# Causal attention scores: from six bf16 terms per head to three fp32r row groups of two heads, with PSUM banks shared out by consumer

## The chip, the cores and the metric

One core of a Trainium2 chip runs the program once per launch. The metric is the device time of that launch in microseconds, the median over executions of the same program. The reference's inputs are fp32, and so are its outputs.

## What is computed

A macaron block: half a local-attention FFN layer stack, then causal attention, then the same layer stack again. Only the middle part matters here:

```python
x = x + _L0_attn_ref(_layernorm(x, axis=-1), W_dq, W_uq, W_dkv, W_uk, W_uv, W_o)
...
c_q = x @ W_dq                       # 2 x 2048 tokens, 256 -> 64
Q = (c_q @ W_uq).reshape(B, S, 16, 16)
c_kv = x @ W_dkv
K = (c_kv @ W_uk).reshape(B, S, 16, 16)
V = (c_kv @ W_uv).reshape(B, S, 16, 16)
scores = einsum('bqhd,bkhd->bhqk', Q, K) / sqrt(16)
attn = softmax(where(causal, scores, -inf))
out = einsum('bhqk,bkhd->bqhd', attn, V) @ W_o
```

Batch 2, 2048 tokens, 16 heads of 16 channels. The scores are large, so they are computed to about fp32 precision from parts of lower precision.

## The kernel before

The program is written by hand for five engine queues that meet at a barrier after each phase (`plan`, line 350): load, norm, two layers, join, norm, causal, norm, two layers, join, store. Only `causal` and the first `join` are touched.

**Units and slots.** `causal` (PE line 925, ACT 1253, DVE 1581, POOL 1799, SP 619) works through 8 units: a batch times a group of 4 heads (`HG`). A unit is worked on in two slots. In the first its queries, keys and values are made and the maximum of each query's scores is found, chunk by chunk; in the second the scores are computed again with keys on the partitions, the maxima already taken off, and go through exp and the product with the values. A slot does the second half of unit u and the first half of unit u+1. So there is a prologue (first half of unit 0), a first slot, six middle slots, a last slot (second half of unit 7 alone), and an end.

**A slot** has 40 steps: query blocks of 512 (`qb` 0 to 3), and for each the key tiles of 128 up to the diagonal (4, 8, 12, 16). In each step PE issues `scores` for heads 0 and 1, `scores` for heads 2 and 3, and `values` of the step before; ACT takes the exp of two heads (line 1293). `slot_plan` (line 370) writes PE's order out: it spreads the items of the next unit over the steps by its own costs for PE and DVE. All engines follow that order. The items are:

- `project` (8 per slot): PE makes Q, K, V of 256 tokens into bank 7; ACT rounds them to bf16 (line 1271) and copies V (1274), DVE takes the rest off (1596). Every second one DVE also makes the middle and low bf16 parts and lays six products' worth of rows out in `STG` (lines 1600 to 1616).
- `turn` (16): eight PE transposes (line 968) of two heads' rows into bank 7; ACT copies them to `QT` or `KTc` (1279).
- `chunk` (160): scores of 128 queries of one head against 512 keys or fewer, over 96 rows (`KS` = 6 terms x 16), a second matmul for the mask on the diagonal, into bank 4 or 5 in turns; DVE takes the maximum (`reduce_max`, line 1621) and frees the bank.
- `split` and `maxima` (4 each): DVE joins the maxima and splits them into three bf16 parts (1625 to 1637), PE turns them into bank 7 (991), ACT copies (1284), and SP sends them to rows 96 to 107 of `QT` by four DMAs (627).
- `flip`, `norm`, `out` (4, 4, 8): the tail of a query block: PE turns the sums, DVE takes reciprocals (1644, 1646), PE turns those, DVE multiplies (1648), PE multiplies by W_o, DVE adds to `XB` (1655), all through bank 7.

**Banks.** Scores use banks 0 to 3, one for each head; chunks banks 4 and 5; values bank 6; everything else bank 7, one use at a time (`take_shared`, line 942, waits until the use before was taken out).

**Join.** Before `causal`, `join` (DVE line 1565) copies ones and zeros into rows 96 to 107 of both `KTc` (line 1570) before it adds the residual back (1578), which SP loads in eight DMAs (608). `norm` and the causal phase follow.

Of the kernel before, what the change touches and what calls it, by code (L numbers as in the profile page):

```python
# [9 lines left out]
F32 = mybir.dt.float32  # L10
BF16 = mybir.dt.bfloat16
# [31 lines left out]
TERMS = 6  # L43
NSTG = 8
KS = TERMS * CD
MROWS = 3 * HG
# [24 lines left out]
def shape_constants():  # L71
# [8 lines left out]
    picks = np.zeros((P, P))  # L80
    for h in range(HG):
        picks[KS + 3 * h:KS + 3 * h + 3, h] = 1.0
    return np.concatenate([ident, mean, causal_q, causal_k, before, causal_q, before, causal_q, none, picks],
# [3 lines left out]
C_ID, C_MEAN, C_CQ, C_CK, C_ODD, C_EVEN, C_FIRST, C_PICK = (k * P for k in (0, 1, 2, 3, 4, 5, 7, 9))  # L87
# [3 lines left out]
def macaron(nc, x, W_dq, W_uq, W_dkv, W_uk, W_uv, W_o, wqkv, q_scale, k_scale, wo, ln_g, ln_b, w1, b1, w2, b2,  # L91
            tables, constants, out, resid, stages=None):
    ds = bass.ds
    with ExitStack() as ctx:
# [11 lines left out]
        with nc.sbuf_tensor("arena", [P, SPACE], F32) as arena:  # L106
            pass
# [87 lines left out]
        WB = cau.take(NG * 192)  # L195
        WO = [cau.take(D) for _ in range(2)]
        CT = cau.take(BLK)
        R1 = cau.take(512).rearrange("p (s r n) -> p s r n", s=2, r=4)
        MXP = cau.take(16 * 4).rearrange("p (g c) -> p g c", c=4)
        NM = cau.take(16)  # L200
        NT1 = cau.take(16)
        NT2 = cau.take(16)
# [5 lines left out]
        PR = cau.take(2 * HG * BLK).rearrange("p (b h n) -> p b h n", b=2, h=HG)  # L208
        Hs = cau.take(512, BF16).rearrange("p (s r n) -> p s r n", s=2, r=4)
        Ms = cau.take(512, BF16).rearrange("p (s r n) -> p s r n", s=2, r=4)  # L210
        Ls = cau.take(512, BF16).rearrange("p (s r n) -> p s r n", s=2, r=4)
        STG = cau.take(2 * 16 * P, BF16).rearrange("p (s g n) -> p s g n", s=2, g=16)
        MS = cau.take(4 * P, BF16).rearrange("p (r n) -> p r n", r=4)
        MT = cau.take(BLK, BF16)
        LVE = cau.take(4)
        LRS = cau.take(4)

        blocks = Cut(arena)
        blocks.at = cau.at
# [3 lines left out]

        QT = [cau.take(HG * N, BF16).rearrange("p (h n) -> p h n", h=HG) for _ in range(2)]
        KTc = [cau.take(HG * N, BF16).rearrange("p (h n) -> p h n", h=HG) for _ in range(2)]
# [92 lines left out]
        c_picks = sem("c_picks")  # L318
# [4 lines left out]
        c_hi = sem("c_hi")  # L323
        c_v = sem("c_v")
        c_mid = sem("c_mid")
        c_lo = sem("c_lo")
        c_placed = sem("c_placed")
        shared_full = sem("shared_full")
        shared_kept = sem("shared_kept")
        s1_ready = sem("s1_ready")  # L330
        s1_max = sem("s1_max")
# [1509 lines left out]
```

## Time and profile before

| | us |
|---|---|
| three runs | 4620.1, 4623.09 (median), 4632.78 |
| the profiled execution | 4631.53 |
| its span, first to last instruction | 4629.4 |
| busy in the span: PE, DVE, ACT, POOL | 3999.4, 3020.2, 2325.8, 1254.3 |
| mean granted TensorE clock | 0.949 of 2.4 GHz |

Busy time of PE counts each matmul from its start to its modelled end, so matmuls that stream right behind one another overlap in it. Idle time is put down to what ended it. A row of a wait says who waited for whom, how long in total, how many times and the longest. "issue" is time in which an engine waited for nothing that the profile shows.

### The profile page before, as it was taken

What the parts mean: (1) busy time and instruction counts of PE and PEld (TensorE: products, weight loads), DVE (VectorE), ACT (ScalarE), POOL (GpSimd) and SP (SyncE); (2) the same over time, 40 slices, a digit from 0 to 9 for tenths busy, and PEclk for the clock granted to TensorE, in tenths of its full rate; (3) what the DMA queues carried; (4) which work ended last, traced back from release to release, by engine and by line L of the source; (5) the groups of instructions that cost most, each with busy time, mean ns of one, the idle gap of its engine ahead of it and who ended that gap; (6) DMA issues with size and microseconds to landing.
All of it is one profiled execution on the core that took longest, in us unless ns stands there. A gap on an engine that the chain in (4) does not pass through costs nothing. (4 is left out here: it accounts for less than half of the span.)

```text
span 4629.4 us, 82419 instructions
## 1 busy us (share of the span) xinstructions
PE 3999.4 (86%) x26720; PEld 2776.4 (60%) x26720; DVE 3020.2 (65%) x6604; ACT 2325.8 (50%) x4681; POOL 1254.3 (27%) x1029
## 2 busy tenths in 40 slices
PE   5999898899999578888888888887999898999897
PEld 4888776788767333333333333325888676888775
DVE  3888744788744476675665766716888545888644
ACT  2666543566644114555455455563666543666532
POOL 2666400666500100000000000004666202666300
PEclk8999999999999858999999999998999998999998
DMA  3000100000000100000000000001000100000002
GB/s 128 1 0 0 44 0 13 1 0 0 0 7 0 39 2 2 2 3 3 3 3 3 3 3 2 3 37 50 1 0 0 44 0 13 1 0 0 7 0 73
DMA packets 43484, 56.96 MB, mean 12 GB/s; under 512 B 20016, under 2 KB 35200, under 8 KB 42496
## 3 DMA queue, kind: packets, MB, share of 16 engines
q1 hardware_dynamic: 43264, 54.16, 3.4%
q8 instruction: 121, 1.98, 0.2%
q14 instruction: 99, 0.81, 0.1%
HBM read 39.98 MB, written 12.59 MB: 11 GB/s over the span
## 5 line engine op out<-in xcount | busy, mean ns | idle before, releaser
L659 PE MATMUL banks<-arena 128*32 128x512 f32 (+14 forms) x5504 | 1131.1, 465 | 177.6 <-DVE arena L1621 108.7
L1621 DVE TENSOR_REDUCE arena<-banks 128x1 f32<-128x512 f32 (+3 forms) x1280 | 721.3, 606 | 203.6 <-PE banks L659 189.5
L659 PEld LDWEIGHTS banks<-arena 128*32 128x32 f32 (+3 forms) x5504 | 352.9, 111 | 825.7 <-DVE arena L1621 471.3
L1293 ACT ACTIVATE arena<-banks 128x1024 f32<-128x1024 f32 (+3 forms) x640 | 561.1, 895 | 463.7 <-PE banks L659 459.2
L1156 ACT ACTIVATE local_space<-local_space 128x256 f32<-128x256 f32 x1024 | 506.3, 496 | 399.0 <-DVE local_space L1443 399.0
L659 PE MATMUL banks<-local_space 64*128 64x256 f32 (+1 forms) x6144 | 505.6, 316 | 3.5 <-DVE local_space L1414 3.5
L1734 POOL TENSOR_TENSOR local_space<-local_space 128x1024 f32<-128x1024 f32 x128 | 302.0, 2359 | 623.9 <-DVE local_space L1391 623.9
L659 PEld LDWEIGHTS banks<-local_space 64*128 64x128 f32 (+1 forms) x6144 | 413.2, 155 | 65.7 <-issue 46.6
L1736 POOL TENSOR_TENSOR local_space<-local_space,half_neg 128x16 f32<-128x16 f32 x128 | 374.7, 2927 | 23.0 <-DVE local_space L1424 23.0
L1808 POOL COPY arena<-XA 128x512 f32 (+1 forms) x32 | 34.5, 1077 | 1273.7 <-DVE arena L1600 1252.0
L659 PE MATMUL banks<-wq_hi,hT_hi 128*128 128x512 f32 x768 | 316.2, 412 | 57.1 <-DVE layer_space L1457 56.1
L659 PE MATMUL banks<-local_space,layer_space 128*128 128x128 f32 x2048 | 262.6, 281 | 108.6 <-DVE local_space L1428 108.6
L1499 DVE SCALAR_TENSOR_TENSOR mlp_space<-banks,layer_space,mlp_space 128x512 f32<-128x512 f32 (+1 forms) x192 | 141.7, 747 | 310.9 <-ACT mlp_space L1210 166.9
L659 PEld LDWEIGHTS banks<-local_space,layer_space 128*128 128x128 f32 x2048 | 238.2, 191 | 159.1 <-DVE local_space L1428 157.7
L659 PE MATMUL banks<-wq_hi,hT_lo 128*128 128x512 f32 x768 | 304.9, 397 | 0.0
L659 PE MATMUL banks<-wq_lo,hT_hi 128*128 128x512 f32 x768 | 303.8, 396 | 0.0
L659 PE MATMUL banks<-hn_hi,w_hi 128*128 (+1 forms) x704 | 294.1, 418 | 0.0
L1443 DVE CUSTOM_DVE_ANT_0 local_space<-banks,const 128x256 f32<-128x256 f32 x800 | 281.9, 413 | 1.9 <-PE banks L659 1.9
L659 PE MATMUL banks<-hn_hi,w_lo 128*128 (+1 forms) x704 | 276.0, 392 | 0.0
L659 PE MATMUL banks<-hn_lo,w_hi 128*128 (+1 forms) x704 | 275.3, 391 | 0.0
L741 PE MATMUL banks<-const,local_space 128*128 128x128 f32 x2048 | 246.4, 273 | 5.0 <-DVE local_space L1443 3.8
L1740 POOL TENSOR_TENSOR local_space<-local_space 128x1024 f32<-128x1024 f32 x128 | 244.0, 1906 | 10.1
(147 smaller groups left out, 7130.0 us busy)
## 6 DMA issues: line engine op xcount, KB each, us to landing
resid<-XB SPq DMA_DIRECT2D x2, 4098.0 KB, 12.6
layer_space<-in_tables SPq DMA_DIRECT2D x4, 2048.0 KB, 15.7
layer_space<-in_L_ffn_wqkv SPq DMA_DIRECT2D x4, 1536.0 KB, 11.3
XB<-resid SPq DMA_DIRECT2D x12, 512.0 KB, 7.3
layer_space<-in_L_ffn_w SPq DMA_DIRECT2D x8, 640.0 KB
arena<-in_L_attn_x SPq DMA_DIRECT2D x8, 512.0 KB, 5.0
out<-arena SPq DMA_DIRECT2D x8, 512.0 KB, 3.0
mlp_space<-in_L_ffn_w SPq DMA_DIRECT2D x20, 128.0 KB
```

The source lines that it names most:

```text
L659: return nc.tensor.matmul(*a, **k)
L741: last = nc.tensor.transpose(banks[:, P_BANK[g], c:c + P], S[:, 2 * g + h, s * P:(s + 1) * P], ident)
L1156: nc.scalar.activation(S[:, h, :], S[:, h, :], ACT.Exp, bias=MX[:, h:h + 1], scale=-1.0, accum_out=SUM[:, h:h + 1]).then_inc(p_done, 1)
L1293: nc.scalar.activation(PR[:, t % 2, 2 * hp:2 * hp + 2, 0:w], banks[:, 2 * hp:2 * hp + 2, 0:w], ACT.Exp, scale=CSCALE).then_inc(e_done, 1)
L1443: nc.vector.tensor_tensor_reduce(out=S[:, hd, :], in0=banks[:, S_BANK[g // 2][h], (g % 2) * 256:(g % 2 + 1) * 256], in1=mask, scale=-1.0, ...
L1499: nc.vector.scalar_tensor_tensor(out=AG[0:z, c % 2, :], in0=banks[0:z, 2 + c % 2, :], scalar=b1_sb[0:z, 0, c:c + 1], in1=G[0:z, c % 2, :], ...
L1621: nc.vector.reduce_max(MXP[:, r * HG + h, kc:kc + 1], banks[:, 4 + i % 2, 0:w], AX.X).then_inc(s1_max, 1)
L1734: gt(QK, T1, T2, ALU.add).then_inc(qk_sum, 1)
L1736: gt(RN[:, r % 2, :], SSc, half_neg[:, :], ALU.pow).then_inc(rn_done, 1)
L1740: gt(qk, qk, RN[:, r % 2, :].unsqueeze(2).to_broadcast([P, 2 * LH, LD]), ALU.mult).then_inc(k_scaled, 1)
L1808: cp(CT, XA[:, 0, ds((v // NG) * WIDTH + 1 + m * BLK, BLK)]).then_inc(c_ct, 1)
```

## The change

The six bf16 terms become three groups of 16 rows in fp32r (high times high, high times low, low times high) and two rows for the maxima: `KS` = 48 rows, 50 used, in a half of the array of `KR` = 64 rows. Two heads lie in one tile, one in partitions 0 to 63, one in 64 to 127, and each matmul of scores or chunks becomes a pair of matmuls, one for each half, into two banks.

- `project` and `turn` go. A new `prod` (8 per slot) multiplies a 3-fold copy of the weights by the latents `CT`, in fp32, straight into the rows that the scores need, two heads' queries into one bank and keys into the next. ACT copies both out with a bias (it makes the two ones of the maxima's rows); POOL rounds the copy to fp32r and takes it off the rows that hold low parts (`split` on POOL: a copy, a multiplication, two additions). `vals` (2 per slot) makes the values.
- DVE loses all of the projection's work and two of the steps of the maxima's split.
- Banks: 0 to 3 are two pairs taken in turns by all that ACT consumes (scores, `prod`, `vals`, `maxima`); 4 to 6 are a ring for all that DVE consumes (chunk pairs, `flip`, `norm`, `out`); 7 has the values.
- PE's waits on the ring, the turns and POOL are made by an instruction of their own (`wait_alone`: a wait and an increment).
- Ones and zeros in `KTc` are no longer written in `join`. POOL copies the weights and latents of each unit.
- The plan has new positions and costs.

```diff
-TERMS = 6
-NSTG = 8
-KS = TERMS * CD
-MROWS = 3 * HG
+KS = 48
+KR = 64
...
+        OWN_CAUSAL = 10720
+        LATE = 6160
...
+            QT, KTc = ([[causal_ctx.enter_context(nc.sbuf_tensor(f"c_{name}{par}{pair}", [P, N], F32R)) for pair in range(2)]
+                        for par in range(2)] for name in ("q", "k"))
...
-            pe_cost = {"flip": 0.55, "norm": 0.55, "out": 1.2, "project": 0.95, "turn": 0.75, "maxima": 0.55}
-            dve_cost = {"flip": 0.8, "norm": 0.7, "out": 0.7, "project": 1.4, "split": 1.4}
+            pe_cost = {"flip": 0.55, "norm": 0.55, "out": 0.95, "prod": 1.0, "first": 1.0, "vals": 2.0, "maxima": 0.6}
+            dve_cost = {"flip": 0.8, "norm": 0.7, "out": 0.7, "split": 0.5}
...
-        PROJECT_AT = ((0, 1), (6, 7), (11, 12), (18, 19))
-        TURN_AT = ((3, 4, 5, 5), (9, 9, 10, 11), (14, 15, 16, 17), (21, 22, 23, 24))
+        PROD_AT = ((33, 34), (0, 1), (6, 7), (14, 15))
+        VALS_AT = (2, 9)
...
+        RING = (4, 5, 6)
+        PV = 7
+        BANKS_OF = dict(chunk=2, flip=1, norm=1, out=1)
...
+                def take_ring(kind, v, it):
+                    at = USES[kind].index((it, 0)) + BANKS_OF[it[0]] - 1 - len(RING)
+                    if at >= 0:
+                        wait_alone(pe, dve_free, freed_at(kind, v, *USES[kind][at]))
+                    elif kind != PROLOGUE:
+                        wait_alone(pe, dve_free, before_slot(N_USES, kind, v))
+
+                def take_turn(kind, v, it):
+                    if kind != PROLOGUE or TURNS[kind].index(it) >= 2:
+                        wait_alone(pe, act_free, turn_at(kind, v, it) - 2)
...
+                        for s in range(2):
+                            rows = slice(DC * s, DC * s + DC)
+                            last = mm(banks[:, turn_bank(kind, it) + s, :], q[rows, pair * P:(pair + 1) * P],
+                                      CT[rows, m * BLK:(m + 1) * BLK], start=True, stop=True)
+                        last.then_inc(act_full, 1)
...
-                        last = mm(bank[:, 0:w], QT[par][0:KS, h, (4 * qb + r) * P:(4 * qb + r + 1) * P],
-                                  KTc[par][0:KS, h, kc * BLK:kc * BLK + w], start=True, stop=(kc < qb))
+                        for h in range(2):
+                            rows = slice(KR * h, KR * h + KR)
+                            last = mm(banks[:, ring_bank(kind, it, h), 0:w], QT[par][pair][rows, (4 * qb + r) * P:(4 * qb + r + 1) * P],
+                                      KTc[par][pair][rows, kc * BLK:kc * BLK + w], start=True, stop=(kc < qb))
                         if kc == qb:
-                            last = mm(bank[:, r * P:(r + 1) * P], identb, causal_qb, start=False, stop=True)
-                        last.then_inc(s1_ready, 1)
+                            for h in range(2):
+                                last = mm(banks[:, ring_bank(kind, it, h), r * P:(r + 1) * P], identb, causal_qb, start=False, stop=True)
+                        last.then_inc(dve_full, 1)
...
-                        last = mm(bank[:, 0:w], KTc[par][0:KS + MROWS, hd, kt * P:(kt + 1) * P],
-                                  QT[par][0:KS + MROWS, hd, qb * BLK + j * P:(qb + 1) * BLK], start=True, stop=not diag)
+                        last = mm(banks[:, b + h, 0:w], KTc[par][hp][rows, kt * P:(kt + 1) * P],
+                                  QT[par][hp][rows, qb * BLK + j * P:(qb + 1) * BLK], start=True, stop=not diag)
...
+                        nc.scalar.activation(XS[pair], banks[:, b:b + 2, :], ACT.Identity,
+                                             bias=const[:, C_PART + 2:C_PART + 3]).then_inc(act_free, 1)
...
-                    for par in range(2):
-                        last = cp(KTc[par][KS:KS + MROWS, :, :],
-                                  const[KS:KS + MROWS, C_PICK:C_PICK + HG].unsqueeze(2).to_broadcast([MROWS, HG, N]))
-                    last.then_inc(c_picks, 1)
...
+                def split(ready, v, par, m, pair):
+                    i = 2 * m + pair
+                    wait_alone(pool, act_free, ready)
...
+                    cp(HI, XS[pair]).then_inc(c_high, 1)
...
+                    gt(HM, HI.bitcast(F32), less, ALU.mult).then_inc(c_part, 1)
+                    wait_alone(pool, c_part, v * 8 + (i + 1))
+                    gt(QT[par][pair][:, m * BLK:(m + 1) * BLK], XS[pair][:, 0, :], HM[:, 0, :], ALU.add)
+                    gt(KTc[par][pair][:, m * BLK:(m + 1) * BLK], XS[pair][:, 1, :], HM[:, 1, :], ALU.add).then_inc(c_split, 1)
```

## Rows read from the trace of the kernel before

**Rows 1.** Busy time by stage: stretch, length, engines, clock, DMA share, GB/s
```profile
core 0: us, PE busy (x) PEld busy (x) DVE busy (x) ACT busy (x) POOL busy (x), PEclk, DMA share, GB/s
1606.00:1757.00 151.00, 109.91 (x391) 42.84 (x392) 105.49 (x215) 23.85 (x37) 5.15 (x5) 0.53 0.01 2
1757.00:1935.50 178.50, 149.29 (x1006) 61.75 (x1006) 118.47 (x248) 94.73 (x122) 4.31 (x4) 0.96 0.01 2
1935.50:3012.60 1077.10, 893.81 (x5951) 372.87 (x5948) 704.77 (x1464) 555.63 (x721) 24.99 (x23) 0.96 0.01 3
3012.60:3112.20 99.60, 89.84 (x592) 28.90 (x592) 13.09 (x24) 68.54 (x84) 0.00 (x0) 0.98 0.01 1
```

**Rows 2.** Timeline of ACT: the last query block's sums kept, which ends a slot
```profile
1935.53 0.60 ACT L1303 ACTIVATE arena<-banks 128x512 f32<-128x512 f32 x1
...
3012.65 0.60 ACT L1303 ACTIVATE arena<-banks 128x512 f32<-128x512 f32 x1
```

**Rows 3.** Waits in the six middle slots, longest in total first
```profile
engine line waited for: us in total, times, longest us
ACT arena L1293 <- PE banks L659: 378.1, 230, 5.2
PEld banks L659 <- DVE arena L1621: 339.2, 572, 3.1
DVE arena L1621 <- PE banks L659: 149.5, 277, 1.9
```

**Rows 4.** DVE's groups in the six middle slots: busy us, mean ns, idle before
```profile
L1621 DVE TENSOR_REDUCE arena<-banks 128x1 f32<-128x512 f32 (+2 forms) x960 | 539.9, 606 | 157.6 <-PE banks L659 149.5 <-DVE arena L1648 2.7
L1655 DVE TENSOR_TENSOR XB<-banks,XB 128x512 f32 x48 | 33.0, 688 | 82.1 <-PE banks L659 82.1
L1596 DVE TENSOR_TENSOR arena<-banks,arena 128x256 f32<-128x256 f32 x48 | 20.3, 422 | 69.5 <-ACT arena L1274 68.6
...
L1611 DVE COPY arena<-arena 128x256 bf16<-128x256 bf16 x24 | 5.0, 210 | 0.0
```

**Rows 5.** ACT's groups in the six middle slots
```profile
L1293 ACT ACTIVATE arena<-banks 128x1024 f32<-128x1024 f32 x481 | 423.4, 896 | 382.0 <-PE banks L659 378.1
L1279 ACT ACTIVATE arena<-banks 96x1024 bf16<-96x1024 bf16 x96 | 97.7, 1018 | 51.7 <-PE banks L968 51.7
```

**Rows 6.** Timeline of PE: fp32r matmuls; then scores, a mask and values in a slot
```profile
300.69 0.40 PE L659 MATMUL banks<-wq_hi,hT_lo 128*128 128x512 f32 x1
300.92 0.40 PE L659 MATMUL banks<-wq_hi,hT_hi 128*128 128x512 f32 x1
...
1937.83 0.22 PE L659 MATMUL banks<-maskb 128*128 128x128 bf16 x1
1937.89 0.33 PE L659 MATMUL banks<-arena 108*128 108x384 bf16 x1
1938.05 0.22 PE L659 MATMUL banks<-maskb 128*128 128x128 bf16 x1
1938.20 1.07 PE L659 MATMUL banks<-arena 128*32 128x512 f32 x8
```

**Rows 7.** PE's groups at 309.3 to 311.5 (local attention, pairs of 64 rows, fp32)
```profile
L659 PE MATMUL banks<-local_space 64*128 64x256 f32 x16 | 2.0, 389 | 0.0
```

**Rows 8.** Timeline of PE: fp32 over 128 rows, one after another
```profile
1591.88 3.70 PE L659 MATMUL banks<-XA,arena 128*128 x8 [1.12 <-ACT XA L1257]
```

**Rows 9.** POOL's groups over the whole span
```profile
L1734 POOL TENSOR_TENSOR local_space<-local_space 128x1024 f32<-128x1024 f32 x128 | 302.0, 2359 | 623.9 <-DVE local_space L1391 623.9
L1740 POOL TENSOR_TENSOR local_space<-local_space 128x1024 f32<-128x1024 f32 x128 | 244.0, 1906 | 10.1
L1808 POOL COPY arena<-XA 128x512 f32 x28 | 30.3, 1082 | 1215.0 <-DVE arena L1600 1215.0
```

**Rows 10.** Timeline of DVE in the prologue: the first chunks, and ten wide ones
```profile
1633.03 0.51 DVE L1621 TENSOR_REDUCE arena<-banks 128x1 f32<-128x128 f32 x2 [1.39 <-PE banks L659]
...
1727.34 6.86 DVE L1621 TENSOR_REDUCE arena<-banks 128x1 f32<-128x512 f32 x10
```

**Rows 11.** Timeline: DVE in the first join; SP and DVE in the second join
```profile
1511.75 13.98 DVE L1570 CAST arena<-const 12x8192 bf16<-12x8192 f32 x2 [0.42 <-ACTq L514]
1525.76 10.54 DVE L1578 SCALAR_TENSOR_TENSOR XB<-XA,XB 128x1026 f32<-128x1026 f32 x8
...
4592.45 5.33 SPq L608 DMA_DIRECT2D XB<-resid  x8
...
4599.61 7.94 DVE L1578 SCALAR_TENSOR_TENSOR XB<-XA,XB 128x1024 f32<-128x1024 f32 x6 [0.31 <-DMA XB<-resid]
```

**Rows 12.** One PE wait by an instruction of its own (line 781, local attention)
```profile
L781 PEldq EVENT_SEMAPHORE  x124: 51/51/51, 127.0 to 4339.2; - x124
```

More of the change, by code:

```diff
@@ new lines, in macaron @@
+        RING_AT.append((RING_AT[LAST] + N_USES[LAST]) % 3)
+        TAKES_TURN = ("first", "prod", "vals", "maxima")
+        TURNS = [[it if it[0] in TAKES_TURN else ("scores", t, it[1]) for t, items in enumerate(plan_) for it in items
+                  if it[0] in TAKES_TURN or it[0] == "scores"] for plan_ in PLANS]
+        N_TURN = [len(items) for items in TURNS]
+        assert all(n % 2 == 0 for n in N_TURN)
+        for kind in (PROLOGUE, FIRST, MIDDLE):
+            at = TURNS[kind].index
+            assert at(("vals", 0)) < at(("maxima", 0)) and at(("vals", 1)) < at(("maxima", 2))
+            assert max(at(("vals", 1)), at(("prod", 3, 1))) < at(("prod", 0, 0))
@@ L996, in tail @@
+                        last.then_inc(act_full, 1)
+                def tail(kind, u, par, it):
                     _, qb = it[0:2]
-                    take_shared(at)
+                    take_ring(kind, u + 1 if it[-1] == "own" else u + 2, it)
+                    bank = banks[:, ring_bank(kind, it), :]
                     if it[0] == "flip":
@@ new lines, in item @@
+                    act.wait_ge(act_full, turn_at(kind, v, it))
+                    b = turn_bank(kind, it)
+                    if what in ("first", "prod"):
+                        m, pair = (0, it[1]) if what == "first" else it[1:3]
+                        at = v + 1 if what == "prod" and m == 0 else v
+                        if not (kind == PROLOGUE and what == "first"):
+                            act.wait_ge(c_split, at * 8 + (2 * m + pair - 1))
+                        nc.scalar.activation(XS[pair], banks[:, b:b + 2, :], ACT.Identity,
+                                             bias=const[:, C_PART + 2:C_PART + 3]).then_inc(act_free, 1)
+                    elif what == "vals":
+                        half = it[1]
+                        nc.scalar.activation(VS[par][:, 8 * half:8 * half + 8, :, 0:CD],
+                                             banks[:, b, :].rearrange("p (t h d) -> p t h d", t=8, h=HG),
+                                             ACT.Copy).then_inc(act_free, 1)
@@ L1581, in causal @@
             def causal(n):
[L1582 to L1587 removed]
+                nm = NM.rearrange("p (r h) -> p r h", r=4)
@@ new lines, in unit @@
+                def unit(before, kind, v, par):
+                    prepare(before, v, par)
+                    for pair in range(2):
+                        it = ("prod", 0, pair) if before is not None else ("first", pair)
+                        split(turn_at(before if before is not None else PROLOGUE, v if before is None else v - 1, it), v, par, 0, pair)
+                    if kind is None:
+                        return
+                    for m in range(1, 4):
+                        for pair in range(2):
+                            split(turn_at(kind, v, ("prod", m, pair)), v, par, m, pair)
```

445 lines of the change are left out of this document (202 added, 243 removed).

## The prediction

> **What bounds the kernel now.** I read the stages first. The change touches the causal phase and the join before it, so only 1606 to 3112 us and some 25 us ahead of it can move. The prologue takes 151 us at a granted clock of 0.53 (TensorE at its 1.2 GHz level nearly throughout), the first slot 178.5, six middle slots 1077.1, the last slot and the end 99.6 [rows 1]. The sums that end a slot are kept at 1935.53 and 3012.65 with six slots between, so a middle slot is 1077.1 / 6 = 179.5 us [rows 2].
>
> No engine fills it. By busy time DVE has 704.8 / 6 = 117.5, ACT 92.6, POOL 4.2 [rows 1]. For PE I count starts, since its busy time holds the ends of the pipeline too. A matmul of 512 columns holds the array 0.23 (300.69 to 300.92), 384 columns 0.16, a mask 0.06 [rows 6]. A values group of four heads runs 1.07, less the 0.17 by which a row outlasts the next start: 0.90. An fp32 instruction of 512 columns takes 3.70 / 8 = 0.46 [rows 8]; an fp32 product is two. A middle slot then holds 35 of chunks (96 wide x 0.23, 64 on the diagonal x 0.14, 64 masks), 35 of scores, 31 of values, 25 of the rest (projection 5.5, turns 7.7, tails and maxima 11.5), and 80 changes of the array's shape for values. Such a change costs 0.09 (a mask lasts 0.06, yet the values after it start 0.15 later [rows 6]), so 7. Sum 132.
>
> The remaining 47 of 179.5 are waits, and who waits shows their kind: exp for scores (378 us in six slots), weight loads for DVE's maxima (339), the maxima for PE (149.5) [rows 3]. PE stands in order behind a full bank, then DVE stands idle while PE does scores and values. A chunk loads one bank of two, so DVE has at most 1.2 us of work ahead; a values group plus the way back is longer than that beside the smaller chunks. DVE's additions in the tails waited 82.1 and its projection steps 69.5 [rows 4], both behind bank 7's one-at-a-time turn.
>
> **The change part by part**, for a middle slot.
>
> *Two heads at a time.* Sixteen fp32 instructions of 256 columns over 64 rows took 2.0 us together [rows 7]; singly they would take 16 x 0.23 = 3.7 [rows 8]. So the two halves run together, and a pair costs about 0.24. Chunks: 48 x 0.24 + 32 x 0.15 + 64 masks x 0.06 = 20 instead of 35. Scores: likewise 20 instead of 35. Values stay 31. Eight `prod` at 0.92 and two `vals` at about 1 replace projection and turns (13.2): the rest is 21 instead of 25.
>
> *Changes of shape.* The masks (over 128 rows) now lie between matmuls of 64 rows: two changes for each of 64 pairs with masks, 80 for values, 40 for tails and maxima, 248 in all: 248 x 0.09 = 22 instead of 7. PE: 20 + 20 + 31 + 21 + 22 = 114. The Trainium skill, "TensorEngine Tiling (Array Packing)", Key Properties, says that a change of tiling mode drains TensorE. By a full drain (the 0.17 of the rows) PE would be 134, above now's 132; the row's 0.09 speaks for a part of one.
>
> *PE's waits by themselves.* Some 190 instructions that wait and increment. A wait alone lasts 51 ns on PE [rows 12], 10 us if none is hidden; most stand where PE waits anyway. No row has one that increments; between 0 and 0.17 each (if it lets the pipeline run out) that is 0 to 32. I take 5, the wait's row being nearest. A gain is excluded: nothing is removed for them.
>
> *DVE* keeps the maxima, 539.9 / 6 = 90, and loses ten lines of projection (L1596 to L1611 in the rows' order by cost, 100.5 / 6 = 16.7) [rows 4] and two of five steps of each split (1.5): 117.5 - 18 = 99. *ACT* loses 16 copies of 1.02 and gains 8 of the same size [rows 5]: some 80. *POOL* gains 8 splits. A copy of 1024 columns by twice L1808's 1.08 is 2.2, the multiplication 1.9 as L1740, the two additions of 512 half of L1740's 1.9 to L1734's 2.4 each, 2.2: 6.3 with little for its waits [rows 9]. With four copies of 1.08 and two small ones: 8 x 6.3 + 5.3 = 56 a slot, where it now does 4. Beside 140 us that is hidden: PE's first use of a split lies six steps or more behind its `prod` and two splits are 13 us; if POOL took over 10 us a split, the next unit's first chunks (five steps behind their `prod`) would stand.
>
> *The slot.* PE has 119, DVE 99. At least 119, then; if the same share is waited as now (179.5 / 132 = 1.36) it would be 162. Between: three banks and two maxima at each issue put 1.8 us of work before DVE, more than a values group, and bank 7's queue is split in two. I take off half of the waiting's share: 119 x 1.18 = 140. Then the stall is PE in order behind the ring, in the steps from 16 on, where two to four pairs stand.
>
> *The stages.* Six middle slots: 6 x (179.5 - 140) = 237 less. The first slot, of the same make: 178.5 x 140 / 179.5 = 139, 39 less. The last: scores halve by 15, but changes add 8 and ACT's exps (70.6 of them [rows 5]) come near: 8 less. Prologue: POOL copies (5.3), `prod` at the low clock (2), ACT (1), POOL's split (6.3) put the first pair at 1621 and the second at 1627, where the first maximum now is at 1633.0 [rows 10]. From there to 1757 are 124; without the projection's 16.7 on DVE 107, so the end is near 1735: 21 less, since wide maxima already run at 0.686 each, DVE's own pace [rows 10]. Join: the copies into `KTc` hold DVE 13.98 before the additions of 10.54; the second join, which has none, is done 15.1 us after its DMAs' issue (4592.45 to 4607.54), the first 24.6 after its start [rows 11]. The DMAs are late next: 9 less.
>
> Sum: 237 + 39 + 8 + 21 + 9 = 314. The profiled execution took 4631.5 (its span 4629.4 and 2 around it), 8.4 above the median of the runs shown: 4631.5 - 314 - 8.4 = 4309, so **4310**.
>
> **The rivals.**
>
> 1. *PE or DVE sets the slot* with hardly a wait: 120 us. For it: the ring is deeper and ACT has its own banks. Against: PE's order is still fixed. 7 x 20 less than the forecast: 4170.
> 2. *The waits keep their share*: 162. For it: PE and DVE are as evenly loaded as before, with one order for both. Against: the bounded cushion was the cause of many. 7 x 22 more: 4464.
> 3. *The halves don't run together* for fp32r, so that the change doesn't do what it says: 31 more on PE, (119 + 31) x 1.18 = 177 a slot; only join, prologue and little else are left: about 4570. Against it: rows 7.
> 4. *The clock falls*, slower than before. In the prologue, with DVE setting the pace, it is 0.53; in the slots 0.96 [rows 1]. With pairs run together PE streams less in each slot, so it could stay at 1.2 GHz there. Then its 92 us of streaming take twice as long: 119 + 92 = 211 a slot, 7 x 71 more than the forecast, 4810. It decides from 314 / 497 = 63% of the slots' time at that level, where it has used up all that is gained elsewhere. Against it: a PE that slows down becomes the bound again, and busier. The Trainium skill, "TensorE: Matmul & The Clock Gate", Part 1, calls the low clock the default that activity releases; the trace agrees in the prologue, and by that rule this rival would come true if DVE's pace left PE too idle.
>
> **How the numbers follow.** Forecast (slots of 125 to 155): 0.62. Rival 1: 0.16. Rival 2: 0.14. Rival 3: 0.03. Rival 4, and whatever else ends above the time before: 0.05. The range is the forecast's with rivals 1 and 2 at its ends, and takes in the waits by themselves (0 to 32 a slot) and the drains (0 to 20): 4175 to 4450. Within 0.3% (14 us), about what a measurement of this kernel can tell from no change: 0.01. Faster 0.94, slower 0.05.
>
> **What would show each step.** The keeps that end the middle slots 125 to 155 us apart; pairs of 64-row matmuls starting within 10 ns; DVE's maxima with less idle before them than 149.5; DVE near 100 and PE's changes at 0.09; POOL at some 55 a slot with 6 us a split, none waited for by PE; no fp32-to-bf16 copy in the join; the prologue near 130 us, still at about 0.5. Wrong: a slot's clock under 0.8, PE waiting for POOL, or halves one after another.

## The result and the profile after

The changed kernel takes **4561.07 us** (median of 4 runs, 4557.97 to 4566.75), 0.9862 of the time before (95% interval 0.9844 to 0.988; the kernel before, timed beside it, took 4624.61): faster by 63 us, less than 2% but clear of the scatter, where 314 were forecast, and outside the range. The profiled execution took 4566.75, its span 4564.6, 64.8 less than the span before.

By stage first. The columns are those of [rows 1]; the causal phase starts at 1602.6, the first exp of scores is at 1764.9, and the two later bounds are the last keeps of the first and of the seventh slot.

```profile
1602.60:1764.90 162.30, 92.53 (x318) 42.50 (x318) 93.04 (x172) 15.93 (x19) 59.30 (x52) 0.55 0.00 1
1764.90:1931.10 166.20, 147.75 (x894) 60.31 (x896) 102.77 (x189) 84.83 (x99) 45.99 (x38) 0.88 0.01 2
1931.10:2945.40 1014.30, 873.54 (x5376) 369.85 (x5372) 625.12 (x1150) 502.96 (x590) 275.59 (x228) 0.91 0.01 2
2945.40:3040.70 95.30, 88.31 (x580) 31.09 (x580) 11.02 (x20) 67.73 (x83) 0.00 (x0) 0.95 0.00 1
```

Six middle slots take 1014.3, so one takes 169.05 instead of 179.5 [rows 2]. DVE's work fell from 117.5 to 625.1 / 6 = 104 (forecast 99), and the clock from 0.96 to 0.91. The busy time of PE hardly moved: 145.6 a slot instead of 149 [rows 1]. The terms, all in us:

| stage | before | forecast | after |
|---|---|---|---|
| join and latents, up to the start of the phase | 1606.1 | -9 | 1602.6 (-3.5) |
| prologue, up to the first exp | 156.8 | -21 | 162.3 (+5.5) |
| first slot | 172.6 | -39 | 166.2 (-6.4) |
| six middle slots | 1077.1 | -237 | 1014.3 (-62.8) |
| last slot | 91.2 | -8 | 95.3 (+4.1) |
| after it | 1525.5 | 0 | 1523.8 (-1.7) |

Who waits in the six middle slots, and DVE's largest groups there (columns as [rows 3] and [rows 4]):

```profile
ACT late_space L1313 <- PE banks L673: 383.1, 288, 4.1
DVE arena L1606 <- PE banks L673: 228.5, 291, 7.4
PE banks L673 <- DVE arena L1606: 106.3, 220, 1.2
DVE XB L1639 <- PE banks L673: 85.2, 42, 4.5
```

```profile
L1606 DVE TENSOR_REDUCE arena<-banks 128x1 f32<-128x512 f32 (+3 forms) x958 | 541.4, 607 | 248.3 <-PE banks L673 228.5 <-DVE arena L1632 1.1
L1639 DVE TENSOR_TENSOR XB<-banks,XB 128x512 f32 x48 | 33.2, 691 | 85.2 <-PE banks L673 85.2
```

The maxima were to idle less than the 149.5 of [rows 4]; they idle 228.5. DVE stands for PE longer, and PE for DVE's maxima 106.3: each still waits for the other in turn. (The 339.2 of [rows 3] was idle time of the weight loads, another measure than the 106.3.)

Where in the slot does this lie? One slot of each kernel, parted at the first exp of step 16; first the kernel before, then the changed one.

```profile
2653.50:2728.80 75.30, 59.83 (x413) 27.89 (x411) 32.23 (x80) 40.91 (x58) 3.29 (x3) 0.91 0.01 3
2728.80:2833.50 104.70, 91.33 (x582) 35.28 (x583) 85.28 (x165) 51.81 (x63) 1.04 (x1) 0.98 0.01 2
```

```profile
2432.60:2507.10 74.50, 68.53 (x394) 29.51 (x394) 31.93 (x63) 36.29 (x44) 24.71 (x19) 0.84 0.01 2
2507.10:2603.40 96.30, 77.36 (x504) 32.25 (x504) 72.56 (x130) 47.41 (x56) 21.21 (x20) 0.97 0.01 3
```

Steps 0 to 15 took as long as before, with PE now busy 0.92 of them and DVE 0.43; what was gained, was gained in steps 16 to 39. Over all six slots, by the same bounds, the means are 73.5 and 106.0 before, 73.6 and 95.4 after. (The expectations below add DVE's durations one by one, 78 and 93 us in the late steps; the rows count overlaps once.)

What PE does, seen in PE's and DVE's timeline of the changed kernel (start, duration, instruction, idle time before it and who ended it):

```profile
2582.14 0.44 PE L673 MATMUL banks<-c_k,c_q 64*128 64x384 f32 x2
2582.52 0.28 PE L673 MATMUL banks<-maskb 128*128 128x128 bf16 x2
2582.73 0.49 PE L673 MATMUL banks<-c_q,c_k 64*128 64x512 f32 x2
2582.84 1.02 DVE L1606 TENSOR_REDUCE arena<-banks 128x1 f32<-128x384 f32 x2 [0.24 <-PE banks L673]
2583.54 0.44 PE L673 MATMUL banks<-c_k,c_q 64*128 64x384 f32 x2 [0.32 <-DVE arena L1606]
2583.91 0.28 PE L673 MATMUL banks<-maskb 128*128 128x128 bf16 x2
2584.13 0.50 PE L673 MATMUL banks<-c_q,c_k 64*128 64x512 f32 x2
2584.24 1.02 DVE L1606 TENSOR_REDUCE arena<-banks 128x1 f32<-128x384 f32 x2 [0.38 <-PE banks L673]
2584.94 0.50 PE L673 MATMUL banks<-c_k,c_q 64*128 64x512 f32 x2 [0.31 <-DVE arena L1606]
```

A loop can be read here: pair at 2583.54, DVE's first maximum at 2584.24, next pair at 2584.94. A pair takes two of the ring's three banks, so PE may issue the next one when the *first* maximum is done; from there the way back over PE to DVE is longer than the one maximum that DVE has left. So DVE idles 0.38 and PE 0.31 in a loop of 1.40. The two halves of a pair do run together: over the six slots the second half of a chunk pair starts 3 ns after the first, in the median.

Two views more: PE's waits as instructions of their own in the six slots (count, shortest, median and longest in ns), and POOL's groups of the split over the whole phase.

```profile
L517 PEldq EVENT_SEMAPHORE  x1191: 51/51/51, 1931.3 to 2944.8; - x199
```

```profile
L1806 POOL TENSOR_TENSOR arena<-c_h,const 128x1024 f32<-128x1024 f32 x66 | 125.0, 1893 | 18.1 <-POOL c_h L1802 18.1
L1809 POOL TENSOR_TENSOR c_k<-arena 128x512 fp32r<-128x512 f32 x66 | 83.9, 1271 | 0.0
L1808 POOL TENSOR_TENSOR c_q<-arena 128x512 fp32r<-128x512 f32 x66 | 83.8, 1270 | 12.1 <-POOL arena L1806 12.1
L1802 POOL CAST c_h<-arena 128x1024 fp32r<-128x1024 f32 x66 | 68.5, 1038 | 921.1 <-ACT arena L1292 921.1
```

There are 198 such waits a slot. A split is 1.04 + 1.89 + 1.27 + 1.27 = 5.5 us, forecast 6.3.

### The profile page after: what moved, and what is told of

Read it like the earlier page. It is cut to its first block and busy times, and to the rows that moved or that the text cites. A ratio compares the mean times of both kernels' runs of the same rounds, so it can differ in the third digit from the quotient of the medians.

```text
span 4564.6 us, 81209 instructions
## 1 busy us (share of the span) xinstructions
PE 3968.2 (87%) x25960; PEld 2780.4 (61%) x25960; DVE 2899.0 (64%) x6186; ACT 2254.5 (49%) x4507; POOL 1593.7 (35%) x1316
## 3 DMA queue, kind: packets, MB, share of 16 engines
q8 instruction: 117, 1.92, 0.2%
## 5 line engine op out<-in xcount | busy, mean ns | idle before, releaser
L1313 ACT ACTIVATE late_space<-banks 128x1024 f32<-128x1024 f32 (+3 forms) x640 | 557.9, 895 | 473.0 <-PE banks L673 468.4
L1718 POOL TENSOR_TENSOR local_space<-local_space 128x1024 f32<-128x1024 f32 x128 | 301.4, 2354 | 625.6 <-DVE local_space L1411 625.6
L673 PE MATMUL banks<-c_k,c_q 64*128 64x512 f32 (+3 forms) x1280 | 343.0, 522 | 183.5 <-DVE arena L1606 176.4
L673 PEld LDWEIGHTS banks<-c_k,c_q 64*128 64x128 f32 x1280 | 146.7, 207 | 439.6 <-issue 433.9
L673 PE MATMUL banks<-late_space,arena 128*32 128x512 f32 (+4 forms) x2824 | 409.4, 598 | 3.9 <-POOL late_space L1794 3.9
L1802 POOL CAST c_h<-arena 128x1024 fp32r<-128x1024 f32 x66 | 68.5, 1038 | 921.1 <-ACT arena L1292 921.1
L673 PE MATMUL banks<-c_q,c_k 64*128 64x512 f32 (+3 forms) x1280 | 302.4, 470 | 39.1 <-ACT arena L1292 26.3
L1744 POOL TENSOR_TENSOR mlp_space<-mlp_space,half_neg 128x4 f32<-128x4 f32 x32 | 32.2, 1007 | 747.4 <-DVE mlp_space L1500 747.4
```

What stands on the lines that cost most here:

```text
L673: return nc.tensor.matmul(*a, **k)
L1313: nc.scalar.activation(PR[:, t % 2, 2 * hp:2 * hp + 2, 0:w], banks[:, b:b + 2, 0:w], ACT.Exp, scale=CSCALE).then_inc(act_free, 1)
L1718: gt(QK, T1, T2, ALU.add).then_inc(qk_sum, 1)
L1744: gt(RS4, VE, half_neg[:, 0:4], ALU.pow).then_inc(m_rs, 1)
L1802: cp(HI, XS[pair]).then_inc(c_high, 1)
```

## The experiments

Each kernel was timed against the kernel before; ratios are to it, with their 95% intervals. The stages come from each kernel's trace: the prologue from the first maximum to the first exp, the slot as a sixth of the time between the last keeps of the first and the seventh, the last slot from keep to keep. They are of one execution each; the last slot, whose work is the same in many of these kernels, shows how far that scatters (90.7 to 95.4 where its code is the changed kernel's).

| kernel | us | ratio | prologue | slot | last |
|---|---|---|---|---|---|
| before | 4623.09 | 1 | 129.8 | 179.5 | 91.2 |
| changed | 4561.07 | 0.9862 [0.9844, 0.988] | 149.9 | 169.0 | 95.3 |
| e1_half | 4556.37 | 0.9868 [0.9849, 0.9886] | 132.8 | 169.1 | 92.3 |
| e1_wide | 4497.56 | 0.9729 [0.9713, 0.9746] | 124.9 | 163.6 | 95.4 |
| e2_plain | 4492.43 | 0.9719 [0.9702, 0.9735] | 140.1 | 160.8 | 92.1 |
| e3b_nomask_all | 4479.17 | 0.9685 [0.9669, 0.9701] | 139.7 | 159.8 | 88.5 |
| e4_wide_plain | 4464.32 | 0.9652 [0.9633, 0.9672] | 121.9 | 158.0 | 95.0 |
| e8_floor | 4360.68 | 0.9427 [0.9409, 0.9445] | 115.8 | 145.8 | 87.8 |
| e9_twice | 4715.21 | 1.0183 [1.0163, 1.0203] | 161.3 | 189.1 | 95.2 |
| e14_same_rows | 5049.24 | 1.09 [1.0867, 1.0933] | 180.4 | 230.9 | 112.6 |
| e15_shape | 4637.25 | 1.0011 [1.0, 1.0022] | 156.7 | 178.0 | 93.8 |
| e7_dve | 4559.86 | 0.9857 [0.9833, 0.988] | 148.8 | 168.4 | 92.3 |
| e12_dve_on_e4 | 4463.19 | 0.9645 [0.9629, 0.9661] | 123.0 | 160.5 | 95.1 |
| e13_before_dve | 4628.95 | 1.0003 [0.9993, 1.0012] | 129.9 | 179.5 | 91.2 |
| e18_dve_ahead | 4589.21 | 0.9925 [0.9902, 0.9948] | 150.7 | 172.2 | 90.7 |
| e10_plan | 4484.12 | 0.969 [0.9655, 0.9725] | 149.9 | 159.1 | 90.7 |
| e11_all | 4379.71 | 0.9474 [0.9454, 0.9494] | 124.9 | 147.0 | 92.1 |
| e16_merged | 4380.05 | 0.9456 [0.9438, 0.9473] | 126.0 | 145.4 | 96.4 |
| e17_plan6 | 4363.98 | 0.9419 [0.94, 0.9438] | 127.2 | 144.9 | 90.5 |
| e19_before_plan | 4653.4 | 1.0063 [1.0038, 1.0088] | 131.5 | 182.2 | 91.3 |

### The ring's lead, and the waits that stand alone

**e1_half**: every half waits for its own bank and reports by itself (DVE then waits for each half).

```diff
-                        take_ring(kind, v, it)
                         for h in range(2):
+                            take_ring(kind, v, it, h)
                             last = mm(banks[:, ring_bank(kind, it, h), 0:w], ...)
+                            if kc == qb: last = mm(..., identb, causal_qb, ...)
+                            last.then_inc(dve_full, 1)
```

> Each half of a chunk pair waits for its own bank and reports by itself, so the ring holds two maxima ahead of DVE instead of one; the halves, and on the diagonal their masks, then come one after another. Theory A (the pair waits for the first maximum of the pair before; the way back to DVE is 0.83 us, and 0.60 us of work is left): the prologue shortens from 168 to about 135 us, a middle slot from 169 to about 145, in all about 4360 us (4290 to 4430). Theory B (PE's own time sets the slot, with the drains where the shape of the array changes): some 48 x 0.21 + 32 x 0.4 = 23 us a slot more on PE, so 4650 to 4750. Theory C (the waits that stand as instructions of their own cost the time): 80 more of them a slot at some 0.13 us, 10 us a slot more, about 4640. Theory D (the granted clock): more streaming on PE, so a clock above 0.91 in the slots, and a few per cent at most: 4500 to 4560.

**e1_wide**: the same for the 48 wide pairs alone.

> As the run before, but only the 48 wide pairs of a slot are parted; the 32 pairs on the diagonal are issued together as in the changed kernel, and each half reports as soon as its mask is issued. Theory A: the wide pairs gain, the diagonal ones keep their stall of about 0.45 us (32 x 0.45 = 14 us a slot), so slower than the run before by 7 x 14 less what the halves' changes of shape cost there (32 x 0.2 = 6 a slot): 4350 to 4480, and above the run before. Theory B: 48 x 0.21 = 10 us a slot more than the changed kernel, 4630. Theory C: 48 more waits at 0.13 us, 6 us a slot more, 4600.

Theory A was right in the prologue and nearly wrong in the slots: both times lie above its ranges, e1_half by 126 us. (e1_half's 4556 lies in theory D's range, but its slots are as long as the changed kernel's at a clock of 0.92 instead of 0.91; what it gained, it gained in the prologue.) The prologue falls by 17 and 25 us. DVE's timeline there, changed kernel first, then e1_wide:

```profile
1715.78 1.29 DVE L1606 TENSOR_REDUCE arena<-banks 128x1 f32<-128x512 f32 x2 [0.38 <-PE banks L673]
1717.45 1.29 DVE L1606 TENSOR_REDUCE arena<-banks 128x1 f32<-128x512 f32 x2 [0.38 <-PE banks L673]
```

```profile
1705.54 7.27 DVE L1608 TENSOR_REDUCE arena<-banks 128x1 f32<-128x512 f32 x12 [0.34 <-PE banks L673]
```

A pair came every 1.67 us and left DVE idle for 0.38; parted, twelve maxima follow one another at 7.27 / 12 = 0.61. In the slots parting all pairs gains nothing, and parting the wide ones 5.4 us: of the 10.7 us a slot that PE no longer waits for the ring in e1_wide (106.3 us in six slots, then 42.1) about half goes to halves that no longer start together (13 us a slot lie between their starts, some of it waiting; 0.3 in the changed kernel).

**e2_plain**: the waits in `take_ring` and `take_turn` on the matmul itself.

```diff
-                        wait_alone(pe, dve_free, freed_at(kind, v, *USES[kind][at]))
+                        pe.wait_ge(dve_free, freed_at(kind, v, *USES[kind][at]))
...
-                        wait_alone(pe, act_free, turn_at(kind, v, it) - 2)
+                        pe.wait_ge(act_free, turn_at(kind, v, it) - 2)
```

> The waits for a ring bank and for a turn pair are put on the matmul that needs them instead of on an instruction of their own before it. Theory C (these instructions cost 0.1 to 0.17 us each, some 160 a slot): 16 to 27 us a slot less, 4370 to 4450. Theory A: only the way back of a ring pair shortens by the 0.08 between the waiting instruction and the weight load, 80 x 0.08 = 6 us a slot and 3 in the prologue at the most: 4510 to 4560. Theory B: no change, 4555 to 4570.

**e9_twice**: those `wait_alone` calls twice over.

> Each waiting instruction for a ring bank or a turn pair on PE stands twice; the second has nothing to wait for, so only its own 51 ns are added, some 163 in a slot. Theory P (PE's instructions in order are the slot's path): 163 x 51 ns = 8.3 us a slot, in all 4561 + 8 x 8.3 = 4620 to 4630 us. If the gain of the plain waits came from the weight loads that can then be made ahead (nothing to do with the 51 ns): within 10 us of the changed kernel, 4555 to 4570.

**e4_wide_plain**: e1_wide and e2_plain together.

> The two edits that helped, together: wide pairs parted with a wait for each half, and these waits (and those for the turn pairs) on the matmul itself. If they take different costs (the ring's lead of one maximum; 51 ns on PE for each waiting instruction), they add, and the 48 waits more of the parted pairs no longer cost 2.4 us a slot: 4561 - 64 - 69 - 17 = 4411 us (4395 to 4430), a middle slot of 153. If both only shorten the same way back from DVE's first maximum to the next pair: 4450 to 4485, a middle slot of 158 to 161.

Of 1191 such instructions in six slots 1139 went, 190 a slot, and a slot is 8.3 us shorter, 44 ns for each of their 51, if all of it is theirs: the clock rose along, from 0.91 to 0.95. The time lies between the ranges of theories A and C. Doubling them adds 190 x 51 ns = 9.7 and costs 20, above the range of theory P; the clock falls along (0.83 in the row of the six slots), and no run parts its share from theirs:

```profile
1960.40:3094.80 1134.40, 975.36 (x5376) 393.63 (x5376) 622.80 (x1150) 504.69 (x589) 275.79 (x228) 0.83 0.01 2
```

Together with the parted pairs the gains do not add: 4464 is not the 4411 of two separate costs, and lies in the range (4450 to 4485) for two edits that shorten the same way back to DVE.

### Masks, changes of shape, and whether the halves save anything

**e3b_nomask_all** and **e8_floor** (the latter on e4_wide_plain) leave the mask matmuls of `chunk` and `scores` out.

> Leaves out all masks of chunks and scores (128 a slot), so that the triangle above the diagonal is not cut off in the 128-wide blocks on the diagonal. Theory B (drains at the changes of shape between 64-row pairs and 128-row masks): 64 changes each way go, with 128 masks at 0.06, some 64 x (0.14 + 0.13 + 0.1) = 24 us a slot, seven slots and the prologue: about 4390; in the last slot, where no maxima are, some 8 us less. Theory A: the diagonal chunk pairs come back to DVE some 0.45 us sooner, 32 x 0.45 = 14 us a slot at the most, the scores' masks lie beside other waits: 4440 to 4500, and the wide pairs still idle 0.2 us or more before their first maximum.

> The parted wide pairs and the waits on the matmuls, and the masks of chunks and scores left out (128 a slot; the triangle above the diagonal is not cut off in the 128-wide blocks). If PE's path is still what sets the slot, the 9.3 us a slot that the masks cost alone come off again: about 82 below the kernel with both edits, 4330 us. If DVE has become the bound in steps 16 to 39 (77.6 us of work there), only the steps before them and the last slot gain, some 5 us a slot: 40 below it, 4370.

The masks cost 9.3 us a slot in the changed kernel and 12.2 in the quicker one; the prediction's own terms had given them 128 x 0.06 of streaming and 128 changes at 0.09, 19. They are not what was overlooked. (Theory B's 4390 for e3b_nomask_all missed; 4479 is in theory A's range.)

**e14_same_rows**: both halves of every pair, of chunks and of scores, from rows 0 to 63, so that the second head's scores are left out. **e15_shape**: a matmul of 8 columns over 128 rows ahead of each wide pair.

```diff
-                            rows = slice(KR * h, KR * h + KR)
+                            rows = slice(0, KR)
```

```diff
                         take_ring(kind, v, it)
+                        if kc < qb:
+                            mm(banks[:, ring_bank(kind, it), 0:8], identb, causal_qb[:, 0:8], start=True, stop=True)
```

> Both halves of every chunk and score pair read rows 0 to 63, so the second head's scores are the first head's (that part of the computation is changed); the halves then can't run together, and all else stays. Theory P (PE's instructions in order are the path): 96 wide halves at 0.21 us and 64 shorter ones at 0.13 come on top, 29 us a slot and some 9 in the prologue, in all 4561 + 7.5 x 29 = 4770 to 4830; then the pairs do bring the saving that was forecast, and other costs on PE took it back. If a pair's time is set by its weight loads and the drain behind it and not by streaming: under 10 us a slot, 4600 to 4640; then the saving never was there.

> Ahead of each of the 48 wide chunk pairs of a slot stands a matmul over 128 rows with 8 columns into the bank that the pair then writes anew: two changes of the array's shape more for each and hardly any streaming. At the 0.09 us a change that the prediction took: 48 x (2 x 0.09 + 0.05) = 11 us a slot if all lies on the path, 4640. At 0.15 to 0.2 us a change, as the starts in the changed kernel's trace read: 48 x 0.4 = 19 us a slot, 4690 to 4710. If changes are hidden behind DVE's maxima: within 15 us of the changed kernel.

Without running together (the halves then start 338 ns apart, in the median) a slot takes 62 us more, twice the 29 expected of streaming alone; the clock falls too, to 0.71 (last section). So the pairs do save PE's time, as forecast. And 96 changes more cost 178.0 - 169.0 = 9.0 us, **0.094 us** each with their 8 columns, near the 0.09 of the prediction. But here too the clock fell, from 0.91 to 0.88, and no run parts its share, so 0.094 is a change's price with that in it:

```profile
1941.30:3009.40 1068.10, 932.60 (x5664) 390.45 (x5660) 625.13 (x1150) 502.75 (x590) 275.68 (x228) 0.88 0.01 2
```

The Trainium skill, "TensorEngine Tiling (Array Packing)", Key Properties, says that a change of mode drains the engine. The trace agrees in kind: 2582.14 to 2582.52 is 0.38, of which 384 columns stream for 0.16 [rows 6]. On the path a change costs less than that gap.

### Is DVE's time on the path?

**e7_dve**, **e12_dve_on_e4** and **e13_before_dve** put a memset of 62 ns after each maximum, in the changed kernel, in e4_wide_plain and in the kernel before; **e18_dve_ahead** puts the same two per pair ahead of its first maximum.

```diff
                             nc.vector.reduce_max(MXP[:, g, kc:kc + 1], ...).then_inc(dve_free, 1)
+                            nc.vector.memset(SCR[:, 8 * (i % 2) + 4 * h:8 * (i % 2) + 4 * h + 4], 0.0)
```

> A memset of four columns after each maximum, after the bank is given back: some 0.06 us of DVE's time 160 times a slot, 10 us, and nothing on PE or in the ring. Theory P (PE's path sets the slot, DVE stands idle for 65 of 169 us): hidden in that idle time but for the part in which DVE is late, at most 2 us a slot: 4560 to 4575. Theory A (DVE and the ring set steps 16 to 39, where DVE is busy 78 of 95 us): the memsets there, two thirds, show, 6 or 7 us a slot: 4600 to 4620.

> Parted wide pairs and waits on the matmuls, with the memset of four columns (62 ns) after each maximum. In the changed kernel the same memsets cost nothing. Theory S: with the two edits DVE is busy 78 of 89 us in steps 16 to 39, so there it has become the bound, and 114 memsets of 62 ns show to the greater part: 5 us a slot, 4495 to 4510. If PE is still the bound there: within 10 us of that kernel, 4455 to 4475.

> The kernel before, with a memset of four columns (62 ns) after each maximum. If DVE's work set its steps 16 to 39 (busy 93 of 106 us, some 133 maxima), what the change takes from DVE there is the whole gain of the middle slots, and adding 133 x 62 ns = 8 us shows to the greater part: 6 to 8 us a slot, 4665 to 4685. If PE set them: at most 2 us a slot, 4620 to 4640.

> The same two memsets for each chunk pair that cost nothing after the maxima (62 ns each, 160 in a slot), now ahead of the pair's first maximum. Theory L (the path is a loop: a pair on PE, DVE's first maximum, the bank back to PE; what DVE does after the first maximum lies beside it): 0.12 us longer wherever PE waits for the ring, 37 to 60 of the 80 pairs, so 5 to 7 us a slot and 4 to 6 in the prologue: 4600 to 4625. If DVE's time is on no path at all: within 10 us of the changed kernel, 4552 to 4572.

Behind the maxima the memsets cost nothing that the times can tell, in all three kernels (the slot of e12_dve_on_e4 reads 2.4 us longer, but its profiled execution was its slowest, 4470, and that of e4_wide_plain its fastest, 4454). DVE's groups in e7_dve's middle slots list them:

```profile
L1608 DVE MEMSET late_space<- 128x4 f32 x956 | 59.3, 62 | 0.0
```

But they delay DVE by far less than their 62 ns. Twelve maxima in a row, without a wait between them, in e4_wide_plain, and first and last rows of the same twelve with their memsets in e12_dve_on_e4:

```profile
1700.86 7.27 DVE L1608 TENSOR_REDUCE arena<-banks 128x1 f32<-128x512 f32 x12 [0.34 <-PE banks L673]
```

```profile
1703.36 1.30 DVE L1609 TENSOR_REDUCE arena<-banks 128x1 f32<-128x512 f32 x2 [0.31 <-PE banks L674]
...
1710.09 0.68 DVE L1609 TENSOR_REDUCE arena<-banks 128x1 f32<-128x512 f32 x1
```

They take 7.41 instead of 7.27: 12 ns for a memset, since its record lies within those of the maxima beside it. So at most 160 x 0.012 = 1.9 us a slot were added where 10 were meant, some 15 in all and 10 of them in the late steps. For the kernel before that is still a test: its interval is -3 to +6 us, so its late steps are not set by DVE's work alone. For e7_dve and e12_dve_on_e4 the intervals are as wide as the effect, and they leave theory S open.

What speaks against theory S in the changed kernel are the edits that leave DVE's work as it is and change PE's instructions. Two late parts of a slot (steps 16 to 39), of e4_wide_plain and e8_floor:

```profile
2263.20:2352.30 89.10, 82.61 (x502) 33.02 (x502) 70.91 (x130) 47.33 (x55) 21.32 (x20) 0.96 0.01 2
```

```profile
2511.60:2595.50 83.90, 73.74 (x434) 29.46 (x434) 70.20 (x130) 46.80 (x55) 21.36 (x20) 0.94 0.01 2
```

Over six slots the late part takes 109.7 us in e9_twice, 95.4 in the changed kernel, 88.9 in e4_wide_plain and 83.1 in e8_floor, while DVE is busy for 70 to 73 in all of them. So DVE's work alone does not set it. e8_floor came out 104 us below e4_wide_plain, where 82 were expected if PE's path sets the slot and 40 if DVE's work sets the late steps (the times expected, 4330 and 4370, counted from a quicker e4_wide_plain than was measured).

e18_dve_ahead costs 28 us against the changed kernel (3.2 a slot, less than the 5 to 7 expected), which has the sign of theory L: the path runs from PE over DVE's *first* maximum back to PE. It is no proof. The two memsets lengthen the loop of a wide pair in the prologue by 14 ns, from 1.671 to 1.685, and 80 x 14 ns is 1.1 us a slot; the clock fell along, from 0.91 to 0.89, and where the other 2 us come from stays open.

### The written-out order

**e10_plan** scales the planner's costs for PE by 0.7, **e11_all** does so on e4_wide_plain, **e17_plan6** with 0.6; **e19_before_plan** does it to the kernel before. No instruction is added or taken away.

```diff
-                            pe_free = min(pe_free, 0) + step_time - load(pe_cost, t) - main_load(t)
+                            pe_free = min(pe_free, 0) + step_time - 0.7 * (load(pe_cost, t) + main_load(t))
...
-                        pe_free -= 0.27 * part + (0.12 if c[1] == qb else 0)
+                        pe_free -= 0.7 * (0.27 * part + (0.12 if c[1] == qb else 0))
```

> The changed kernel with the planner's costs for PE times 0.7, which moves some 10 us of maxima of each slot from steps 16 to 39 into steps 0 to 15; every instruction stays. Theory S (the slot is two stages: PE's chain sets steps 0 to 15, where DVE works 34 of 74 us, and DVE's maxima with their way back set steps 16 to 39, where it works 78 of 95): the late steps lose 10 x 95 / 78 = 12 us, the early ones gain eight pairs at the 0.46 to 0.6 us that a pair now takes on PE, 4 to 5 us: a slot of some 162, in all 4505 to 4530. Theory P (PE's instructions in order set all of the slot): the same instructions, so within 10 us of the changed kernel, 4550 to 4572.

> Parted wide pairs, waits on the matmuls, and the planner's costs for PE times 0.7. Theory S: 7 us a slot below the kernel with the first two, whose late steps have 78 of 89 us of DVE's work: 4405 to 4430. Theory P: as that kernel, 4455 to 4475.

> The same kernel with the planner's costs for PE times 0.6 instead of 0.7: 1.2 us more of maxima before step 16, and fewer pairs side by side in one step. If spreading is what helped (PE finds the ring free when it comes back from scores and values): 1 to 2 us a slot less, 4365 to 4375. If the moved amount is what counts: 4374 to 4386.

> The kernel before, with the planner's costs for PE times 0.7, which moves 9 of its 160 chunks into steps 0 to 15. If a lopsided order was a cost of the kernel before as well: as in the changed kernel, some 10 us a slot, 4625 - 7 x 10 = 4550 to 4580; then the change itself brought hardly less, and both orders lose the same. If the old order suits the old kernel (its ring holds two single chunks, and PE finds a bank free after each maximum): 4605 to 4635, and the old numbers of the plan became stale only with the change.

The order alone is worth 77 us, and 85 on e4_wide_plain, both times more than either theory gave: by the plan 31 of the 80 pairs now stand in steps 0 to 15 instead of 22, and both parts of the slot are shorter (73.6 to 70.8, 95.4 to 88.3). Groups of three or four pairs side by side, between steps with none, are spread out, and PE then waits less for the ring. PE's wait for the maxima in e10_plan's six slots:

```profile
PE banks L673 <- DVE arena L1606: 70.1, 158, 0.7
```

It was 106.3, so 6 of the 10 us a slot are seen there. Theory P, PE's instructions in order, holds for what is put on PE (e9_twice, e14_same_rows), but not alone: the same instructions in another order take less. In the kernel before the same edit, which moves 9 single chunks of 160 there, costs 0.6%. The old plan's numbers suited the old kernel; the new plan's, written for the new kernel, did not suit it. e17_plan6 at **4364 us** (0.9419), at the lower end of what spreading was to give, is the quickest kernel of the study that computes the whole reference; one slot of it, parted as above:

```profile
2030.50:2095.60 65.10, 61.70 (x422) 27.93 (x420) 41.37 (x85) 36.66 (x45) 25.52 (x19) 1.00 0.01 2
2095.60:2175.50 79.90, 71.26 (x476) 28.08 (x476) 60.33 (x108) 45.74 (x55) 20.75 (x20) 0.99 0.01 4
```

**e16_merged**, on e11_all, puts both masks of a step behind its second score pair.

> On the kernel with parted wide pairs, waits on the matmuls and the planner's costs times 0.7: the masks of a step's two score pairs stand together behind the second pair, so that 16 steps of a slot have two changes of shape less; the first pair's exp starts later. Theory P: 16 x 0.25 to 0.3 = 4 to 5 us a slot less, 4340 to 4355. If the exps are late then (ACT behind PE): no gain, 4372 to 4395.

No gain: 4380.05 against 4379.71, so theory P's 4340 to 4355 missed. That the first exp's later start eats the saved changes fits, but no run shows it.

## Why the prediction was wrong

- **The step that failed** is "the slot": "three banks and two maxima at each issue put 1.8 us of work before DVE ... I take off half of the waiting's share: 119 x 1.18 = 140". Nothing came off: 169 / 119 = 1.42, where the kernel before had 1.36. It counted the ring's work at the moment of issue; what matters is what DVE has left when the *next* pair may go, and that is one maximum, 0.61 us, less than the way back of about 1 us (a loop of 1.67 less the first maximum's 0.69). In the prologue e1_wide shows that loss by itself. In the slots the timeline shows the same loop, and e1_wide gains 5.4 us there; how much PE waits in it is set by the written-out order: 10 us a slot by e10_plan, 11 from e4_wide_plain to e11_all. The diff showed the planner's new costs; the prediction did not ask whether the order that they give suits the new ring.
- **Rival 2** (the waits keep their share, 162 a slot) was the mechanism, at a chance of 0.14, and its 4464 still missed: a slot was 7 us longer, the prologue 26 longer than forecast, the last slot 12, the join 5.5. (The range ended at 4450, below that rival's own figure.)
- **PE's own time**: the waits by themselves were taken at 5 and gave back 8.3 when they went, within their bounds; running halves together was right (e14_same_rows), and 0.09 a change fits (0.094 in e15_shape, with the fall of the clock in it); the masks were taken dearer than they are. That PE's own time is 119 was not measured as such.
- **The clock** fell to 0.91, most of it in steps 0 to 15 (0.84 in the row above): rival 4 came true in small. In e9_twice, where PE is made to wait more, it fell further, to 0.83. What the fall costs by itself no run shows.
- **Prologue**: the first two pairs came at 1615.0 and 1620.84, some 6 us earlier than forecast (3.5 of them because the phase began earlier), but "wide maxima already run at 0.686 each, DVE's own pace" was misread: in e1_wide they follow at 0.61. The 0.686 had small waits for the old ring in it, and the new ring's are longer: +5.5 instead of -21, and 25 of these 26.5 come back in e1_wide.
- **Last slot**: -8 was forecast, no gain came. Its wide steps hold two exps of 1.02 us and took some 2.0 before and after, so ACT, it seems, had hidden the scores already; in the same code it scatters by 5 us, so that the +4.1 means nothing.
- **Join**: the additions ended 7.6 us earlier (1528.66 for 1536.30 [rows 11]), as forecast; but sixteen matmuls of the norm then took 3.19 us instead of 1.92 and the eight first latent ones 6.54 instead of 3.70 (at a granted clock of 0.56, so mostly at the 1.2 GHz level), and 3.5 us were left.
- **Right**: the sign; that the halves run together, 3 ns apart, and save PE's time (one after another, in e14_same_rows, a slot takes 62 us more); DVE near 100 (104, a smaller fall than forecast); ACT 84 for 80; POOL 46 for 55, hidden in the slots.

Of the 251 us between forecast and result, 197 come back in e17_plan6 by three edits (order, parted pairs, waits on the matmul). What holds the other 54 stays open; the masks are one candidate (82 us from changed to e3b_nomask_all), but they had been paid for in the forecast.

## What to carry to other kernels

Count a ring's cushion at the moment when the next issue becomes possible, in work that the consumer still has, against the whole way back; a unit of two banks in a ring of three has a cushion of one. An order written out from costs has to be tried with others when the operations change, since wrong costs turn the saving into waits. Split a slot by its steps before taking one share of waiting for all of it, and test a suspected bound by adding work there or by taking it from the other engine. Then read in the trace how much the added work delays its engine: a memset of 62 ns behind a maximum delayed the next one by 12.

## What was not expected of the hardware

In e14_same_rows PE streams more than in the changed kernel, but one half of the rows at a time; the granted clock of its middle slots fell to 0.71, from 0.91:

```profile
2030.30:3415.50 1385.20, 1309.93 (x5376) 595.85 (x5376) 635.28 (x1150) 506.50 (x589) 275.83 (x228) 0.71 0.01 1
```

So 58% of that time was at 1.2 GHz, (1 - 0.71) / 0.5. The Trainium skill, "TensorE: Matmul & The Clock Gate", Part 1, ties the clock to how busy the engine has been. By its row PE was busier here (1309.93 of 1385.20, 0.95, against 873.54 of 1014.30, 0.86) and its clock lower, so the page's rule, with busy time as the profile counts it, doesn't explain this run, and no other run tests what does. Second, 9.7 us of added waits on PE cost 20, with the clock down from 0.91 to 0.83. Third, a memset of 62 ns between two maxima delayed the second by 12 ns.
